# Second normalisation tile by tile, and expert 0's first products for token tile 0 ahead of tile 1

## The chip, the cores and the metric

The kernel runs as one program on the 8 cores of one Trainium2 chip. Each core works on 256 of the 2048 tokens and talks to no other core. The time is the device time in microseconds of the slowest core; profiles are of that core unless another is named.

## What is computed

One transformer block with adaptive layer norm: attention in groups of four tokens, then eight experts, all of them computed for every token and mixed by router weights. Cut to what matters here:

```python
    h = _layernorm(x, axis=-1) * (1 + ca) + sa
    x = x + ga * _L0_attn_ref(h, ...)
    h = _layernorm(x, axis=-1) * (1 + cb) + sb
    x = x + gb * _L0_ffn_ref(h, ...)
...
    def _L0_ffn_ref(hidden_states, w_router, w_gating, w_gate, w_up, w_down):
        # H = 128, E = 8, F = 512
        router_probs = jax.nn.softmax(jnp.einsum('bsh,he->bse', x, w_router), axis=-1)
        gate_weights = jax.nn.softmax(jnp.einsum('bsh,he->bse', x, w_gating) / GATE_TEMP, axis=-1)
        g = jnp.einsum('bsh,ehf->ebsf', x, w_gate)
        u = jnp.einsum('bsh,ehf->ebsf', x, w_up)
        h = jax.nn.silu(g) * u
        expert_out = jnp.einsum('ebsf,efh->ebsh', h, w_down)
        cw = router_probs * gate_weights
        cw = cw / (jnp.sum(cw, axis=-1, keepdims=True) + 1e-09)
        out = jnp.einsum('ebsh,bse->bsh', expert_out, cw)
```

`cb`, `sb` and `gb` are columns of a small product of the condition vector with a weight; everything is float32.

## The kernel before

A core's 256 tokens are two tiles of 128 (`TILES = 2`, `tile(t)`). The five engines have programs of their own, each in the order in which it is written, and meet at semaphores only. SyncE issues all loads at the start: x, the attention weights, `late` (the weights of `gb`, `sb`, `cb`, of the output projection and the router), then the eight experts' weights (`w_raw`, 768 KB each) on one queue.

The stretch that matters lies between attention and the experts. TensorE adds the projection to x in two banks of PSUM (`x1_ps`, line 605, one per tile; `proj_up`). VectorE takes each tile's statistics (`row_stats`, 665), mean and variance (`row_moments`, 671) and adds eps (`row_variance`, 675, one instruction for both tiles). GpSimd raises the two columns to the power of -0.5 (`rstd_of`, 286, one instruction of 128x2) and then computes `cb_one = 1 + cb` (331) and the clipped gate `gb` (299 to 303). ScalarE copies x1 to SBUF (405, when the tile's statistics are taken, since both read the same bank) and the three columns `raw_mods` (407). VectorE subtracts the mean from both tiles (821), then multiplies tile 0 by rstd (824), while ScalarE multiplies tile 1 (410). TensorE transposes both (619, 621); VectorE makes `h2` of tile 0 (829), ScalarE `h2` of tile 1 (413). `h2` is [128 features, 256 tokens], the moving operand of all the experts' products.

TensorE fills its waits with placeholder products whose result nobody reads (`warm`, line 444), in numbers written out by hand: `WARM = {... "x1": 1, "x2": 3, "h2": 2}`; "x2" stand behind the transposes of x1 (614), "h2" behind those of xn.

Then come the experts, in 16 pairs p of 256 hidden columns, two pairs per expert. `up(p)` does two products of 256 tokens for g and two for u (line 459, in `exact`), with the router's logits (507) between g and u of pair 0. ScalarE takes silu(g) (372), VectorE multiplies by u (746, `act_f`), and three pairs later (`LAG`) `down` multiplies with w_down. From expert 3 on, weights and activations are split into a high and a low part, so that each product is three faster ones (464 to 466): ScalarE makes `w_hi` (359), GpSimd `w_lo` (253) while the experts run. ScalarE's first two `w_hi` stand in its program behind the silu of pair 0 and ahead of that of pair 1, and wait for expert 3's weights (`w_in[3]`). VectorE does the router's softmax between the pairs: `route_args` (708 to 715) ahead of pair 0's `act_f`, the rest behind pairs 0, 1 and 2. `u` of pair p waits until `act_f` of pair p-2 is done (`u_free`). The last expert is computed tile by tile (`down_last`, line 453) so that the first half of the output can leave early.

A float32 product shows in the trace as two records of TensorE, a transpose as one.

## Time and profile before

| | |
|---|---|
| time, median of 2 runs | 62.74 us (62.62 to 62.85) |
| the profiled execution | 62.47 us, of which the span on core 0 is 60.8 us |
| spans of the 8 cores | 60.8, 60.6, 59.8, 60.6, 60.1, 60.7, 60.1, 60.5 us |
| granted TensorE clock | 1.000 on every core |
| busy in the span | TensorE 56.2 us (93%), VectorE 33.3, ScalarE 31.8, GpSimd 32.3 |
| chain that ended last | TensorE 79%, DMA 7%, VectorE 6%, the rest under 2% each |

The span runs from the first to the last instruction of the core; the 1.67 us beside it is start and end of the execution. The chain is followed back from the last instruction through what released each step. Engines in the rows: PE is TensorE's products, PEld its weight loads, DVE VectorE, ACT ScalarE, POOL GpSimd. Buffer numbers are left out of names, so g, u, e and m are PSUM banks, and `h` is h2 in this stretch, `x` is x1.

### The profile page before, as it was taken

What the parts mean: (1) busy time and instruction counts of PE and PEld (TensorE: products, weight loads), DVE (VectorE), ACT (ScalarE), POOL (GpSimd) and SP (SyncE); (2) the same over time, 40 slices, a digit from 0 to 9 for tenths busy, and PEclk for the clock granted to TensorE, in tenths of its full rate; (3) what the DMA queues carried; (4) which work ended last, traced back from release to release, by engine and by line L of the source; (5) the groups of instructions that cost most, each with busy time, mean ns of one, the idle gap of its engine ahead of it and who ended that gap; (6) DMA issues with size and microseconds to landing.
All of it is one profiled execution on the core that took longest, in us unless ns stands there. A gap on an engine that the chain in (4) does not pass through costs nothing.

```text
span 60.8 us, 1127 instructions; the slowest of 8 cores (59.8 to 60.8 us)
## 1 busy us (share of the span) xinstructions
PE 56.2 (93%) x382; PEld 52.5 (86%) x382; DVE 33.3 (55%) x95; ACT 31.8 (52%) x63; POOL 32.3 (53%) x52
## 2 busy tenths in 40 slices
PE   2997999999998999999999999999999999999940
PEld 2995999979786988888888999999999999999920
DVE  2063228382665195899014647844877859774630
ACT  4310454193143359989479887675548744712000
POOL 4934943800076000003999999999999990422000
PEclk9999999999999999999999999999999999999999
DMA  0721696999999999999500000000000000000011
GB/s 0 167 98 40 131 221 117 283 316 283 275 328 299 270 324 364 352 340 349 214 0 0 5 0 0 11 0 0 0 5 0 0 0 0 11 0 0 0 43 43
DMA packets 2166, 7.43 MB, mean 122 GB/s; under 512 B 240, under 2 KB 1008, under 8 KB 2160
## 3 DMA queue, kind: packets, MB, share of 16 engines
q1 hardware_dynamic: 2016, 7.29, 40.4%
q8 instruction: 3, 0.05, 0.4%
q10 hardware_dynamic: 144, 0.07, 0.4%
q14 instruction: 3, 0.02, 0.1%
HBM read 7.22 MB, written 0.13 MB: 121 GB/s over the span
## 4 chain that ended last, share of the span: by engine, by line
PE 79%; DMA 7%; DVE 6%; issue 2%; POOL 1%; ACT 1%; SPq 1%; DVEq 0%; ACTq 0%
PE g L459 9%; PE u L459 9%; PE e L459 9%; DMA attn_qk_sb<-attn_qk 7%; PE g L466 4%; PE u L466 4%; PE u L465 4%; PE g L465 4%; PE g L464 4%; PE u L464 4%; PE e L466 3%; PE e L465 3%; PE e L464 3%; PE m L453 3%; PE g L600 3%; PE m L579 2%
## 5 line engine op out<-in xcount | busy, mean ns | idle before, releaser
L253 POOL TENSOR_TENSOR w_lo<-w_raw,w_hi 128x512 fp32r<-128x512 f32 x14 | 17.6, 1285 | 8.9 <-DVE h_lo L850 8.9
L372 ACT ACTIVATE silu_g<-g 128x512 f32<-128x512 f32 x16 | 9.5, 591 | 4.2 <-PE g L466 2.5
L359 ACT ACTIVATE w_hi<-w_raw 128x512 fp32r<-128x512 f32 x14 | 8.3, 621 | 1.1 <-DMA w_raw<-experts 0.9
L746 DVE TENSOR_TENSOR act_f<-silu_g,u 128x512 f32<-128x512 f32 x8 | 5.5, 687 | 5.6 <-issue 2.9
L751 DVE TENSOR_TENSOR act_lo<-u,act_hi 128x512 fp32r<-128x512 f32 x8 | 5.5, 691 | 4.3 <-ACT act_hi L366 4.3
L444 PE MATMUL m<-idle 128*128 128x128 f32 x30 | 6.0, 358 | 1.1 <-DVE idle L771 1.1
L366 ACT ACTIVATE act_hi<-u 128x512 fp32r<-128x512 f32 x8 | 4.8, 597 | 3.9 <-DVE u L746 3.9
L746 DVE TENSOR_TENSOR u<-silu_g,u 128x512 f32<-128x512 f32 x8 | 5.6, 696 | 1.8 <-PE u L466 1.5
L459 PE MATMUL g<-h,w_raw 128*128 128x256 f32 x24 | 6.3, 383 | 0.2 <-ACT h L413 0.2
L464 PE MATMUL g<-h_hi,w_lo 128*128 128x256 f32 x20 | 6.3, 317 | 0.0
L444 PEld LDWEIGHTS m<-idle 128*128 128x128 f32 x30 | 5.4, 266 | 1.1 <-DVE idle L771 1.1
L262 POOL TENSOR_TENSOR acc<-acc,part 128x256 f32<-128x256 f32 x6 | 4.4, 740 | 3.5 <-DVE part L760 3.4
L459 PE MATMUL u<-h,w_raw 128*128 128x256 f32 x24 | 6.2, 382 | 0.0
L459 PE MATMUL e<-act_f,w_raw 128*128 128x256 f32 x24 | 6.2, 378 | 0.0
L466 PE MATMUL g<-h_lo,w_hi 128*128 128x256 f32 x20 | 5.6, 280 | 0.0
L465 PE MATMUL g<-h_hi,w_hi 128*128 128x256 f32 x20 | 5.6, 279 | 0.0
L459 PEld LDWEIGHTS g<-h,w_raw 128*128 128x128 f32 x24 | 4.4, 190 | 0.9 <-ACT h L413 0.4
L459 PEld LDWEIGHTS u<-h,w_raw 128*128 128x128 f32 x24 | 4.5, 190 | 0.6
L286 POOL TENSOR_TENSOR rstd<-var_eps,minus_half 128x2 f32<-128x2 f32 x2 | 1.4, 723 | 6.1 <-DVE var_eps L675 6.1
L459 PEld LDWEIGHTS e<-act_f,w_raw 128*128 128x128 f32 x24 | 4.3, 189 | 0.4
L466 PE MATMUL e<-act_lo,w_hi 128*128 128x256 f32 x16 | 4.5, 280 | 0.0
L466 PE MATMUL u<-h_lo,w_hi 128*128 128x256 f32 x16 | 4.5, 279 | 0.0
(165 smaller groups left out, 127.7 us busy)
## 6 DMA issues: line engine op xcount, KB each, us to landing
w_raw<-experts SPq DMA_DIRECT2D x8, 768.0 KB, 14.8
late_sb<-late SPq DMA_DIRECT2D x1, 264.0 KB, 3.5
attn_qk_sb<-attn_qk SPq DMA_DIRECT2D x1, 192.0 KB, 4.0
attn_v_sb<-attn_v SPq DMA_DIRECT2D x1, 192.0 KB, 3.0
x<-xs SPq DMA_DIRECT2D x1, 132.0 KB, 2.5
mod_a_sb<-mod_a SPq DMA_DIRECT2D x1, 128.0 KB, 3.8
out_t<-acc SPq DMA_DIRECT2D x1, 64.0 KB, 1.6
out_t<-acc ACTq DMA_DIRECT2D x1, 64.0 KB, 1.6
```

The lines of the kernel that those rows point to most:

```text
L253: eng.tensor_tensor(w_lo[:, e - FIRST_SPLIT, m, :], w_raw[:, e, m, :], w_hi[:, e - FIRST_SPLIT, m, :].bitcast(F32), ALU.subtract).then_inc ...
L262: return eng.tensor_tensor(acc[:, :], acc[:, :], part[:, e % 2, :], ALU.add)
L359: act.activation(w_hi[:, e - FIRST_SPLIT, m, :], w_raw[:, e, m, :], ACT.Copy).then_inc(w_hi_done, 1)
L366: act.activation(act_hi[:, p % RING, :], u_ps[p % 2][:, :], ACT.Copy).then_inc(hi_done, 1)
L372: act.activation(silu_g[:, p % 2, :], g_ps[p % 2][:, :], ACT.Silu).then_inc(silu_done, 1)
L444: pe.matmul(bank[:, 0:P], idle[:, :], idle[:, :], start=True, stop=True)
L459: return pe.matmul(out, w_raw[:, e, m, tile(chunk)], moving, start=first, stop=end)
L464: pe.matmul(out, w_lo[:, e - FIRST_SPLIT, m, tile(chunk)], hi, start=first, stop=False)
L465: pe.matmul(out, w_hi[:, e - FIRST_SPLIT, m, tile(chunk)], hi, start=False, stop=False)
L466: return pe.matmul(out, w_hi[:, e - FIRST_SPLIT, m, tile(chunk)], lo, start=False, stop=end)
L746: dve.tensor_tensor(out, silu_g[:, p % 2, :], u_ps[p % 2][:, :], ALU.mult).then_inc(act_done, 1)
L751: dve.tensor_tensor(act_lo[:, p % RING, :], u_ps[p % 2][:, :], act_hi[:, p % RING, :].bitcast(F32), ALU.subtract).then_inc(lo_done, 1)
```

## The change

Statistics, moments, variance and pow of the second normalisation are done tile by tile: GpSimd has two pows of 128x1, and tile 1's statistics stand behind tile 0's variance on VectorE. The mean is subtracted and rstd multiplied in one instruction of VectorE for each tile. TensorE transposes tile 0, runs the two "h2" placeholders, then transposes tile 1. ScalarE now makes h2 of tile 0 and VectorE h2 of tile 1. `cb_one` moves from GpSimd to ScalarE, which reads the column from PSUM and adds one. The first pair (`up_first`) is computed as g and u of tile 0, then g and u of tile 1, in products of 128 tokens; the logits follow behind them. The first normalisation keeps its order.

```diff
@@ -280,10 +280,10 @@
 
         @block.gpsimd
         def _(pool):
-            def rstd_of(i):
-
-                pool.wait_ge(var_ready, i + 1)
-                pool.tensor_tensor(rstd[:, :], var_eps[:, :], minus_half[:, :], ALU.pow).then_inc(rstd_ready, 1)
+            def rstd_of(rows, ready):
+
+                pool.wait_ge(var_ready, ready)
+                pool.tensor_tensor(rstd[:, rows], var_eps[:, rows], minus_half[:, rows], ALU.pow).then_inc(rstd_ready, 1)
 
             links = [0]
 
@@ -326,9 +326,9 @@
             pool.wait_ge(ident_set, 1)
             pool.tensor_tensor(out_b_rep[:, :], idle[:, :], col(OUT_B).to_broadcast([P, P]), ALU.add)
             pool.tensor_tensor(ga_diag[:, :], ident[:, :], gates[:, 0:1].to_broadcast([P, D]), ALU.mult).then_inc(gate_ready, 1)
-            rstd_of(1)
+            for t in range(TILES):
+                rstd_of(slice(t, t + 1), 2 + t)
             pool.wait_ge(mod_b_raw, 1)
-            pool.tensor_scalar(cb_one[:, :], raw_mods[:, CB:CB + 1], 1.0, None, ALU.add).then_inc(cb_ready, 1)
             gate(GB).then_inc(gb_ready, 1)
 
             pool.wait_ge(cw_ready, 1)
@@ -405,12 +405,12 @@
                 act.activation(x1[:, t, :], x1_ps[t], ACT.Copy).then_inc(x1_ready, 1)
             act.wait_ge(mod_b_up, 1)
             act.activation(raw_mods[:, GB:CB + 1], mod_b_ps[:, 0:3 * P:P], ACT.Copy).then_inc(mod_b_raw, 1)
-            act.wait_ge(rstd_ready, 2)
-            act.wait_ge(centred, TILES)
-            act.activation(xn[:, 1, :], xn[:, 1, :], ACT.Copy, scale=rstd[:, 1:2]).then_inc(x2_by_act, 1)
+            act.wait_ge(small_set, 1)
+            act.activation(cb_one[:, :], mod_b_ps[:, 2 * P:2 * P + 1], ACT.Identity, bias=zero_one[:, 1:2]).then_inc(cb_ready, 1)
+            act.wait_ge(mod_b_raw, 1)
             act.wait_ge(cb_ready, 1)
-            act.wait_ge(x2T_up, 2)
-            act.activation(h2[:, tile(1)], x2T_ps[1][:, 0:P], ACT.Identity, scale=cb_one[:, :], bias=raw_mods[:, SB:SB + 1]).then_inc(h2_by_act, 1)
+            act.wait_ge(x2T_up, 1)
+            act.activation(h2[:, tile(0)], x2T_ps[0][:, 0:P], ACT.Identity, scale=cb_one[:, :], bias=raw_mods[:, SB:SB + 1]).then_inc(h2_by_act, 1)
             for p in range(PAIRS):
                 if SPLIT_PAIR < p <= IN_PARTS:
                     high(p - 1)
@@ -493,6 +493,18 @@
                     last = three(u_ps[p % 2][:, c * N:(c + 1) * N], e, 1, first + c, moving)
                 last.then_inc(u_up, 1)
 
+            def up_first():
+                for t in range(TILES):
+                    pe.wait_ge((h2_by_act, h2_by_dve)[t], 1)
+                    for m, bank in ((0, g_ps[0]), (1, u_ps[0])):
+                        for c in range(2):
+                            last = exact(bank[:, c * N + t * P:c * N + (t + 1) * P], 0, m, c, h2[:, tile(t)], True, True)
+                        if t == TILES - 1:
+                            last.then_inc((g_up, u_up)[m], 1)
+                for t in range(TILES):
+                    last = pe.matmul(logits_ps[:, t * 2 * E:(t + 1) * 2 * E], h2[:, tile(t)], w_rg, start=True, stop=True)
+                last.then_inc(logits_up, 1)
+
             def up(p):
                 e, first = p // PAIRS_E, 2 * (p % PAIRS_E)
                 if p % PAIRS_E == 0:
@@ -502,10 +514,6 @@
                 for c in range(2):
                     last = exact(g_ps[p % 2][:, c * N:(c + 1) * N], e, 0, first + c, h2[:, :], True, True)
                 last.then_inc(g_up, 1)
-                if p == 0:
-                    for t in range(TILES):
-                        last = pe.matmul(logits_ps[:, t * 2 * E:(t + 1) * 2 * E], h2[:, tile(t)], w_rg, start=True, stop=True)
-                    last.then_inc(logits_up, 1)
                 u_free(p)
                 for c in range(2):
                     last = exact(u_ps[p % 2][:, c * N:(c + 1) * N], e, 1, first + c, h2[:, :], True, True)
@@ -615,15 +623,16 @@
             last.then_inc(x1T_up, 1)
             warm(WARM["x2"], score_ps)
 
-            pe.wait_ge(x2_by_dve, 1)
-            pe.transpose(x2T_ps[0][:, 0:P], xn[:, 0, :], ident[:, :]).then_inc(x2T_up, 1)
-            pe.wait_ge(x2_by_act, 1)
-            pe.transpose(x2T_ps[1][:, 0:P], xn[:, 1, :], ident[:, :]).then_inc(x2T_up, 1)
-            warm(WARM["h2"], u_ps[0])
-            pe.wait_ge(h2_by_act, 1)
-            pe.wait_ge(h2_by_dve, 1)
+            for t in range(TILES):
+                pe.wait_ge(x2_ready, t + 1)
+                pe.transpose(x2T_ps[t][:, 0:P], xn[:, t, :], ident[:, :]).then_inc(x2T_up, 1)
+                if t == 0:
+                    warm(WARM["h2"], u_ps[0])
             for p in range(IN_PARTS + LAG):
-                if p < FIRST_SPLIT * PAIRS_E:
+                if p == 0:
+                    pe.wait_ge(w_in[0], 16)
+                    up_first()
+                elif p < FIRST_SPLIT * PAIRS_E:
                     up(p)
                 elif p < PAIRS:
                     up_split(p)
@@ -658,21 +667,18 @@
                 ins.then_inc(dve_link, 1)
                 dve.wait_ge(dve_link, links[0])
 
-            def row_stats(rows, ready, counts):
-
-                for t in range(TILES):
-                    dve.wait_ge(ready, counts[t])
-                    dve.bn_stats(stats[:, t, :], rows[t]).then_inc(stats_done, 1)
-
-            def row_moments(i):
-
-                for t in range(TILES):
-                    dve.wait_ge(stats_done, i * TILES + t + 1)
-                    dve.bn_aggr(moments[:, t, :], stats[:, t, :]).then_inc(moments_done, 1)
-
-            def row_variance(i):
-                dve.wait_ge(moments_done, (i + 1) * TILES)
-                dve.tensor_scalar(var_eps[:, :], moments[:, :, 1], LN_EPS, None, ALU.add).then_inc(var_ready, 1)
+            def row_stats(t, rows):
+
+                dve.bn_stats(stats[:, t, :], rows).then_inc(stats_done, 1)
+
+            def row_moments(t, ready):
+
+                dve.wait_ge(stats_done, ready)
+                dve.bn_aggr(moments[:, t, :], stats[:, t, :]).then_inc(moments_done, 1)
+
+            def row_variance(rows, ready):
+                dve.wait_ge(moments_done, ready)
+                dve.tensor_scalar(var_eps[:, rows], moments[:, rows, 1], LN_EPS, None, ALU.add).then_inc(var_ready, 1)
 
             def key_times_query(k_at, q_at, out):
 
@@ -813,20 +822,20 @@
             dve.wait_ge(oT_up, 2)
             dve.tensor_scalar(oT[:, tile(1)], oT_ps[1][:, 0:P], b_v[:, :], None, ALU.add).then_inc(oT_by_dve, 1)
 
-            row_stats(x1_ps, proj_up, (1, 2))
-            row_moments(1)
-            row_variance(1)
+            for t in range(TILES):
+                dve.wait_ge(proj_up, t + 1)
+                row_stats(t, x1_ps[t])
+                row_moments(t, TILES + t + 1)
+                row_variance(slice(t, t + 1), TILES + t + 1)
             for t in range(TILES):
                 dve.wait_ge(x1_ready, t + 1)
-                dve.tensor_scalar(xn[:, t, :], x1[:, t, :], moments[:, t, 0:1], None, ALU.subtract).then_inc(centred, 1)
-            dve.wait_ge(centred, TILES)
-            dve.wait_ge(rstd_ready, 2)
-            dve.tensor_scalar(xn[:, 0, :], xn[:, 0, :], rstd[:, 0:1], None, ALU.mult).then_inc(x2_by_dve, 1)
+                dve.wait_ge(rstd_ready, 2 + t)
+                dve.tensor_scalar(xn[:, t, :], x1[:, t, :], moments[:, t, 0:1], rstd[:, t:t + 1], ALU.subtract, ALU.mult).then_inc(x2_ready, 1)
 
             dve.wait_ge(cb_ready, 1)
             dve.wait_ge(mod_b_raw, 1)
-            dve.wait_ge(x2T_up, 1)
-            dve.tensor_scalar(h2[:, tile(0)], x2T_ps[0][:, 0:P], cb_one[:, :], raw_mods[:, SB:SB + 1], ALU.mult, ALU.add).then_inc(h2_by_dve, 1)
+            dve.wait_ge(x2T_up, 2)
+            dve.tensor_scalar(h2[:, tile(1)], x2T_ps[1][:, 0:P], cb_one[:, :], raw_mods[:, SB:SB + 1], ALU.mult, ALU.add).then_inc(h2_by_dve, 1)
 
             dve.wait_ge(x1T_up, 1)
             dve.tensor_copy(acc[:, :], x1T_ps).then_inc(acc_set, 1)
```

The hunks left out rename semaphores (`x2_ready` for `centred`, `x2_by_act`, `x2_by_dve`) and call the same helpers for the first normalisation with both tiles.

TensorE between the x1 transposes and the second pair, before (u0<-idle are the "h2" placeholders; here the buffers have their numbers):

```order
L444 MATMUL m1<-idle 128x128 x3
L619 MATMUL m0<-ident,xn 128x128 [waits x2_by_dve]
L621 MATMUL g1<-ident,xn 128x128 [waits x2_by_act]
L444 MATMUL u0<-idle 128x128 x2
L459 MATMUL g0<-h2,w_raw 128x256 [waits w_in0,h2_by_dve,h2_by_act]
L459 MATMUL g0<-h2,w_raw 128x256
L507 MATMUL m1<-late_sb,h2 128x16 x2
L459 MATMUL u0<-h2,w_raw 128x256 x2
```

And in the changed kernel:

```order
L444 MATMUL m1<-idle 128x128 x3
L628 MATMUL m0<-ident,xn 128x128 [waits x2_ready]
L444 MATMUL u0<-idle 128x128 x2
L628 MATMUL g1<-ident,xn 128x128 [waits x2_ready]
L459 MATMUL g0<-h2,w_raw 128x128 [waits h2_by_act,w_in0]
L459 MATMUL g0<-h2,w_raw 128x128
L459 MATMUL u0<-h2,w_raw 128x128 x2
L459 MATMUL g0<-h2,w_raw 128x128 [waits h2_by_dve]
L459 MATMUL g0<-h2,w_raw 128x128
L459 MATMUL u0<-h2,w_raw 128x128 x2
L505 MATMUL m1<-late_sb,h2 128x16 x2
```

The "h2" placeholders move from behind tile 1's transpose to ahead of it; the first product waits for h2 of tile 0 alone, and the logits move behind all products of the pair.

VectorE from the statistics of the second normalisation to h2, before:

```order
L665 BN_STATS stats<-e0 128x6 [waits proj_up]
L665 BN_STATS stats<-e1 128x6 [waits proj_up]
L671 BN_AGGR moments<-stats 128x2 [waits stats_done] x2
L675 TENSOR_SCALAR var_eps<-moments 128x2 [waits moments_done]
L821 TENSOR_SCALAR xn<-x1,moments 128x128 [waits x1_ready] x2
L824 TENSOR_SCALAR xn<-xn,rstd 128x128 [waits rstd_ready,centred]
L829 TENSOR_SCALAR h2<-m0,cb_one,raw_mods 128x128 [waits x2T_up,mod_b_raw,cb_ready]
```

And in the changed kernel:

```order
L672 BN_STATS stats<-e0 128x6 [waits proj_up]
L677 BN_AGGR moments<-stats 128x2 [waits stats_done]
L681 TENSOR_SCALAR var_eps<-moments 128x1 [waits moments_done]
L672 BN_STATS stats<-e1 128x6 [waits proj_up]
L677 BN_AGGR moments<-stats 128x2 [waits stats_done]
L681 TENSOR_SCALAR var_eps<-moments 128x1 [waits moments_done]
L833 TENSOR_SCALAR xn<-x1,moments,rstd 128x128 [waits rstd_ready,x1_ready] x2
L838 TENSOR_SCALAR h2<-g1,cb_one,raw_mods 128x128 [waits x2T_up,mod_b_raw,cb_ready]
```

Tile 0's mean and variance now stand ahead of tile 1's statistics, each tile has one instruction between x1 and xn, and VectorE's h2 is made of tile 1, from bank g1.

ScalarE from the x1 copies to the first silu, before:

```order
L405 ACTIVATE x1<-e0 128x128 [waits stats_done]
L405 ACTIVATE x1<-e1 128x128 [waits stats_done]
L407 ACTIVATE raw_mods<-u1 128x3 [waits mod_b_up]
L410 ACTIVATE xn<-xn,rstd 128x128 [waits centred,rstd_ready]
L413 ACTIVATE h2<-g1,raw_mods,cb_one 128x128 [waits x2T_up,cb_ready]
```

And in the changed kernel:

```order
L405 ACTIVATE x1<-e0 128x128 [waits stats_done]
L405 ACTIVATE x1<-e1 128x128 [waits stats_done]
L407 ACTIVATE raw_mods<-u1 128x3 [waits mod_b_up]
L409 ACTIVATE cb_one<-u1,zero_one 128x1 [waits small_set]
L413 ACTIVATE h2<-m0,raw_mods,cb_one 128x128 [waits x2T_up,cb_ready,mod_b_raw]
```

The scaling of xn, which waited for rstd, is gone from ScalarE; `cb_one` stands in its place, and h2 is made of tile 0, from bank m0.

## Rows read from the trace of the kernel before

**Rows 1.** Busy time by stretch: stretch, length, engines, granted clock, DMA share, GB/s.

```profile
19.40:33.20 13.80, 13.79 (x69) 12.14 (x69) 7.39 (x30) 10.38 (x21) 4.90 (x5) 1.00 0.74 252
33.20:56.50 23.30, 23.30 (x189) 22.96 (x188) 15.54 (x25) 14.01 (x25) 18.37 (x19) 1.00 0.01 2
```

**Rows 2.** The chain that ended last, core 0: start, length, what.

```profile
16.91 0.18 DVE var_eps L675
17.16 0.74 POOL rstd L286
17.99 0.33 DVE xn L824
...
21.85 0.86 PE g L459 x4
...
52.32 0.12 PE u L464
```

**Rows 3.** Timeline of TensorE, core 0: start, length, instruction, records, idle before.

```profile
17.05 0.41 PE L614 MATMUL e<-ident,x 128*128 128x128 f32 x2
17.30 0.83 PE L444 MATMUL m<-idle 128*128 128x128 f32 x6
18.37 0.33 PE L619 MATMUL m<-ident,xn 128*128 128x128 f32 x1 [0.23 <-DVE xn L824]
18.53 0.27 PE L621 MATMUL g<-ident,xn 128*128 128x128 f32 x1
...
19.41 1.13 PE L459 MATMUL g<-h,w_raw 128*128 128x256 f32 x4 [0.16 <-ACT h L413]
20.38 0.52 PE L507 MATMUL m<-late_sb,h 128*128 128x16 f32 x4
...
21.69 1.03 PE L459 MATMUL g<-h,w_raw 128*128 128x256 f32 x4
```

**Rows 4.** Timeline of all engines, core 0, second normalisation to h2.

```profile
15.76 0.30 DVE L665 BATCH_NORM_STATS2 stats<-e 128x6 f32<-128x128 f32 x1
...
16.36 0.30 DVE L665 BATCH_NORM_STATS2 stats<-e 128x6 f32<-128x128 f32 x1 [0.31 <-PE e L605]
...
16.69 0.28 ACT L405 ACTIVATE x<-e 128x128 f32<-128x128 f32 x1 [0.33 <-DVE stats L665]
...
17.03 0.17 ACT L407 ACTIVATE raw_mods<-u 128x3 f32<-128x3 f32 x1
...
17.86 0.23 POOL L331 TENSOR_SCALAR cb_one<-raw_mods 128x1 f32<-128x1 f32 x1
...
18.84 0.41 DVE L829 TENSOR_SCALAR h<-m,cb_one,raw_mods 128x128 f32<-128x128 f32 x1 [0.53 <-PE g L621]
18.90 0.46 ACT L413 ACTIVATE h<-g,raw_mods,cb_one 128x128 f32<-128x128 f32 x1 [0.58 <-PE g L621]
```

**Rows 5.** One line, the first normalisation: ns min/median/max, first and last start.

```profile
L786 DVE TENSOR_SCALAR xn<-x,moments,rstd x2: 341/343/345, 5.2 to 5.4; 128x128 f32<-128x128 f32 x2
```

**Rows 6.** The last expert's final products, by line, and TensorE's timeline there.

```profile
L453 PEld LDWEIGHTS m<-act_f,w_raw x16: 187/192/192, 56.3 to 58.0; 128*128 128x128 f32 x16
...
56.40 1.95 PE L453 MATMUL m<-act_f,w_raw 128*128 128x128 f32 x16
```

**Rows 7.** Timeline, core 0: the router's first operation, act_f of pair 0, GpSimd's last split.

```profile
20.93 0.19 DVE L708 TENSOR_REDUCE r_peak<-m 128x4 f32<-128x32 f32 x1 [1.35 <-PE m L507]
...
22.20 0.69 DVE L746 TENSOR_TENSOR act_f<-silu_g,u 128x512 f32<-128x512 f32 x1
...
48.80 0.73 POOL L346 TENSOR_TENSOR h2w_lo<-h2w,h2w_hi 128x256 fp32r<-128x256 f32 x1
```

**Rows 8.** Timeline of core 6: ScalarE's split of expert 3, act_f of pair 1, u of pair 3.

```profile
22.17 0.63 ACT L359 ACTIVATE w_hi<-w_raw 128x512 fp32r<-128x512 f32 x1 [1.67 <-DMA w_raw<-experts]
...
24.35 0.69 DVE L746 TENSOR_TENSOR act_f<-silu_g,u 128x512 f32<-128x512 f32 x1 [1.58 <-ACT silu_g L372]
...
25.34 1.03 PE L459 MATMUL u<-h,w_raw 128*128 128x256 f32 x4
```

More of the change, by code:

```diff
@@ L209, in adaln_block @@
             sem("q_up"), sem("k_up"), sem("q_done"), sem("prod_done"), sem("scores_up"), sem("arg_ready"), sem("exp_done"), sem("probs_ready"), sem("v_up"))
-        pv_done, oT_up, oT_by_act, oT_by_dve, proj_up, x1_ready, centred, x2_by_act, x2_by_dve, x2T_up, h2_by_act, h2_by_dve = (
-            sem("pv_done"), sem("oT_up"), sem("oT_by_act"), sem("oT_by_dve"), sem("proj_up"), sem("x1_ready"), sem("centred"), sem("x2_by_act"), sem("x2_by_dve"),
+        pv_done, oT_up, oT_by_act, oT_by_dve, proj_up, x1_ready, x2_ready, x2T_up, h2_by_act, h2_by_dve = (
+            sem("pv_done"), sem("oT_up"), sem("oT_by_act"), sem("oT_by_dve"), sem("proj_up"), sem("x1_ready"), sem("x2_ready"),
             sem("x2T_up"), sem("h2_by_act"), sem("h2_by_dve"))
@@ L316, in _ @@
             then(pool.memset(pick[:, :, :], 0.0))
-            rstd_of(0)
+            rstd_of(slice(0, TILES), 1)
             pool.wait_ge(xn_ready, TILES)
@@ L772, in _ @@
             dve.memset(cwT[:, :].bitcast(F32), 0.0).then_inc(cwT_cleared, 1)
-            row_stats([x[:, tile(t)] for t in range(TILES)], x_in, (16, 16))
+            dve.wait_ge(x_in, 16)
+            for t in range(TILES):
+                row_stats(t, x[:, tile(t)])
             dve.wait_ge(c_exp_done, 1)
             dve.tensor_scalar(c_silu[:, :], c_exp[:, :], 1.0, None, ALU.add).then_inc(c_link, 1)
-            row_moments(0)
+            for t in range(TILES):
+                row_moments(t, t + 1)
             dve.wait_ge(c_link, 1)
             dve.reciprocal(c_silu[:, :], c_silu[:, :]).then_inc(c_link, 1)
-            row_variance(0)
+            row_variance(slice(0, TILES), TILES)
             dve.wait_ge(c_link, 2)
@@ L814, in _ @@
             dve.tensor_scalar(oT[:, tile(1)], oT_ps[1][:, 0:P], b_v[:, :], None, ALU.add).then_inc(oT_by_dve, 1)
-            row_stats(x1_ps, proj_up, (1, 2))
-            row_moments(1)
-            row_variance(1)
+            for t in range(TILES):
+                dve.wait_ge(proj_up, t + 1)
+                row_stats(t, x1_ps[t])
+                row_moments(t, TILES + t + 1)
+                row_variance(slice(t, t + 1), TILES + t + 1)
             for t in range(TILES):
                 dve.wait_ge(x1_ready, t + 1)
-                dve.tensor_scalar(xn[:, t, :], x1[:, t, :], moments[:, t, 0:1], None, ALU.subtract).then_inc(centred, 1)
-            dve.wait_ge(centred, TILES)
-            dve.wait_ge(rstd_ready, 2)
-            dve.tensor_scalar(xn[:, 0, :], xn[:, 0, :], rstd[:, 0:1], None, ALU.mult).then_inc(x2_by_dve, 1)
+                dve.wait_ge(rstd_ready, 2 + t)
+                dve.tensor_scalar(xn[:, t, :], x1[:, t, :], moments[:, t, 0:1], rstd[:, t:t + 1], ALU.subtract, ALU.mult).then_inc(x2_ready, 1)
             dve.wait_ge(cb_ready, 1)
             dve.wait_ge(mod_b_raw, 1)
-            dve.wait_ge(x2T_up, 1)
-            dve.tensor_scalar(h2[:, tile(0)], x2T_ps[0][:, 0:P], cb_one[:, :], raw_mods[:, SB:SB + 1], ALU.mult, ALU.add).then_inc(h2_by_dve, 1)
+            dve.wait_ge(x2T_up, 2)
+            dve.tensor_scalar(h2[:, tile(1)], x2T_ps[1][:, 0:P], cb_one[:, :], raw_mods[:, SB:SB + 1], ALU.mult, ALU.add).then_inc(h2_by_dve, 1)
             dve.wait_ge(x1T_up, 1)
```

## The prediction

> **What bounds the kernel now.** I read the table by stretches first. From 19.4 us to 56.5 us TensorE is busy without a hole: 13.79 of 13.80 us and 23.30 of 23.30 us, at a granted clock of 1.00, which is its level of 2.4 GHz [rows 1]. So from the first product of expert 0 on, the end of the kernel is the start of that product plus TensorE's own work, as long as nobody makes TensorE wait later. Next the chain of waits, for what lies ahead of that product: var_eps on VectorE (16.91), pow on GpSimd (17.16 to 17.90), the scaling on VectorE (17.99), the transposes (18.37), h2 on ScalarE (18.90 to 19.36), the product at 19.41 [rows 2 to 4]. The reader is to see that this chain is serial, with both token tiles in it at once, and that it sets the start. Then TensorE's own line in the same stretch: it isn't empty there, it runs placeholder products [rows 3]. They matter below.
>
> **The terms, on core 0's clock.**
>
> 1. Statistics. Tile 0's statistics start at 15.76 and end 0.30 later, at 16.06 [rows 4]. Before, var_eps ended at 17.08, 0.42 after the end of tile 1's statistics (16.36 + 0.30) [rows 2, 4]. The same 0.42 for tile 0 alone gives var_eps of tile 0 at 16.48. VectorE is in order, so tile 1's statistics now stand behind it: 16.40 for 16.36, and its var_eps ends at 17.12 for 17.08. Cost for tile 1: 0.04 us. ScalarE copies x1 of tile 1 when those statistics are done, so its copy goes from 16.69 to 16.73, and with it the two x1 transposes and the three placeholders behind them.
>
> 2. Pow on GpSimd, the unknown price. Two columns take 0.73 us; one column has no row. Its bounds: 0.23 us, which a plain 128x1 operation takes on GpSimd [rows 4], and 0.73 us, no saving at all. I take 0.73, the nearest row, since it is the same operation; how its time divides between the columns no row says. A start 0.08 after var_eps, as now, gives rstd of tile 0 at 17.29 and, queued behind it, rstd of tile 1 at 18.01; with 0.23, at 16.79 and 17.43. A small GpSimd operation takes 0.23 us though it has one column [rows 4]. [...]
>
> 3. Normalising in one instruction. VectorE's form with both scalars takes 0.34 us on this shape [rows 5], and starts 0.10 after GpSimd. Tile 0 is ready at 17.29 + 0.10 + 0.34 = 17.73, tile 1 at 18.01 + 0.10 + 0.34 = 18.45. Two subtractions on VectorE and a scaling on ScalarE go; both lay in time in which the engine waited for rstd or are replaced here.
>
> 4. The transposes, where most of tile 0's lead is lost. TensorE is in order. Behind the x1 transposes (17.05) stand three placeholders, six records of 0.11 us from 17.30 on; the next thing can begin at 17.97 [rows 3], and with the 0.04 of step 1 at 18.01. Tile 0's transpose was at 18.37; its data are now ready at 17.73, but it runs at 18.01 and ends at 18.28. So 0.36 us is gained here, not 0.64. Two placeholders follow (four records, 0.44 us), so tile 1's transpose runs at 18.57; its data are there at 18.45. It ends at 18.84, for 18.80 before. This is why the dear pow costs nothing: it would have to be 0.06 us dearer per piece to be felt by that transpose, and some 0.3 us before the products felt it.
>
> 5. h2. ScalarE now takes tile 0: 0.10 after the transpose, 0.46 long [rows 4], so 18.38 to 18.84. The first product starts 0.05 later, at 18.89. It was 19.41 [rows 3]: **0.52 us gained**, because the product waited for the end of tile 1's transpose at 18.80 (18.53 + 0.27) and now waits for the end of tile 0's at 18.28: 0.36 from step 4, and 0.16 since tile 1's transpose followed tile 0's by that much. cb_one moves from GpSimd to ScalarE: one more small activation behind raw_mods (17.03, 0.17 us) [rows 4], done by 17.5, where ScalarE waits until 18.38 anyway: nothing. The gate's operations on GpSimd queue behind two pows, half a microsecond later; their reader, the first combining of an expert's output, is far away.
>
> 6. VectorE makes h2 of tile 1: 18.84 + 0.14 + 0.41 = 19.39. TensorE needs it once tile 0's four products are done, at 18.89 + 0.97 = 19.86. Not waited for; 0.47 in hand.
>
> 7. The products of the first pair. Before: four products of 256 columns and two of logits, from 19.41 to the next pair at 21.69, 2.28 us [rows 3]. Now: eight products of 128 columns, 16 records. The last stage of this kernel has just that, 16 records of 128x128 on w_raw; the whole group lasts 1.95 us, and with the last record taken at 0.27, as the transpose in [rows 3], the other 15 steps are 0.112 each [rows 6]. So 16 x 0.112 = 1.79 against 8 x 0.216 = 1.73 (a group of four is 0.86 long [rows 2]): cost 0.06 us. Twice as many weight loads, but hidden, as they are there. The pair after starts at 18.89 + 2.28 + 0.06 = 21.23, for 21.69.
>
> Sum: 0.52 - 0.06 = 0.46 us earlier. In the products stage the old run has one more 0.1 us step where logits give way to products; in the new order logits stand last and give way once as well, so nothing is taken for that. The small steps between engines are known to some 0.05 us, so I say **0.5 us**.
>
> **A rule against the change.** The trace shows weight loads of 192 ns running under the products of 128 columns at a pace of 0.11 us [rows 6]. The Trainium skill (TensorE: Matmul & The Clock Gate, The mechanism) says that a weight load overlaps with a product in flight only when the row groups differ; all loads here use all rows, so by it load and product would take turns (rival C). The rows disagree with it.
>
> **Is the gain kept to the end?** Three things don't move with TensorE.
> - The router. Its logits now stand behind all eight products: before, VectorE started on them 0.55 after the first logits product (20.38 to 20.93) [rows 3, 7]; now that product is at 18.89 + 0.10 + 1.79 = 20.78, so VectorE starts at 21.33, 0.40 later, and the first act_f behind it ends at 22.20 + 0.40 + 0.69 = 23.29. TensorE wants it for u of pair 2, three groups of 0.86 after pair 1 began: 21.23 + 2.59 = 23.82. In hand 0.53: hidden.
> - Expert 3's weights. ScalarE stands in a wait for their DMA ahead of the silu of pair 1, and the DMA doesn't come sooner. On core 6 the weights come at 22.17, act_f of pair 1 ends at 24.35 + 0.69 = 25.04, and TensorE needs it at 25.34 [rows 8]. With 0.46 us less, TensorE waits there about 0.2 us. Core 6 spans 60.1, 0.7 less than core 0, so it doesn't set the time.
> - GpSimd's w_lo, paced by itself: its last piece, h2w_lo, ends at 49.53 [rows 7], its reader is at 52.32 [rows 2]. 2.8 in hand.
>
> **The forecast.** The profiled execution took 62.47 us (span 60.8). Less 0.5 that is 62.0. The median of the runs is 62.74, 0.27 above that execution; less 0.5, **62.2 us**, 0.8% faster. A measurement of this kernel can tell about 2%, 1.25 us, from no change; this is under it.
>
> **The rivals.**
> - A: the gain is kept (62.2). For it the 23.30 of 23.30 us busy, and the time in hand at each place above. 62%.
> - B: it is partly given back at the weights' DMA: on the core that ends last, expert 3's weights come as late as on core 6, or the fixed times above are late by 0.2 to 0.3. Then 0.2 us is left, 62.5. For it: the DMA share is still 0.74 in that stretch [rows 1] and cores differ in when the weights land; against: the core that ends last is one whose products start late, so its weights are early for it. 22%.
> - C, slower: loads and products of 128 columns take turns, 0.19 + 0.11 = 0.30 us each. 16 of them take 4.8 for 1.73: 3.1 lost, less 0.52 won, 65.3 us. By the rule of the Trainium skill named above this is what would happen. It turns into a loss from (1.73 + 0.52)/16 = 0.14 us per record. Against it stand 16 such records at 0.11 in this same trace. 2%. A weaker form, 0.19 us each (the load alone as pace): 3.0 for 1.73, 0.8 lost, 63.5. 4%.
> - D: the tile by tile order does nothing: GpSimd's second pow or VectorE's order delays tile 1 by over 0.5 us, so that TensorE waits between the tiles. With pow at 1.0 us or more per column. 62.7. 6%.
> - E: more is won, 0.8 us, if the placeholders ahead of the transposes run shorter than I read. 61.9. 4%.
>
> The range from 61.8 to 62.8 holds A, B, D, E and the spread of the runs around their median (62.62 to 62.85). Faster by over 2% needs 1.25 us, more than the whole wait that I see: 3%. Slower by over 2% is C in its full form and the unforeseen: 3%. The rest, 94%, is within 2%.
>
> **What would show it.** In the changed profile: tile 0's transpose about 0.3 us earlier, directly behind the placeholders, tile 1's at its old time; h2 of tile 0 ending near 18.84 on core 0's clock; the first product 0.5 us earlier; its 16 records in about 1.8 us with no idle between tiles; the router's first operation 0.4 us later; TensorE with no hole after. Wrong would be: a hole before u of pair 2 or 3, a pow of one column above 0.8 us, or a record pace above 0.12.

## The result, and the profile after

The changed kernel takes 62.19 us (median of 25 runs, 61.74 to 64.16), the kernel before 62.64 us in the same comparison (24 runs, 62.32 to 63.15). The ratio is 0.9924, with a 95% interval of 0.9899 to 0.9949: 0.48 us or 0.8% faster, between 0.32 and 0.63 us; the two medians themselves are 0.45 us apart. The profiled execution of the changed kernel was a disturbed one, in which cores 2 and 3 came to this part 2 us later than the others, so I read core 4, the longest of the other six.

The spans of cores in the changed kernel (span, mean granted clock):

```profile
core 0: 60.0 us, clock 1.000
...
core 2: 62.4 us, clock 1.000
core 3: 62.1 us, clock 1.000
core 4: 60.3 us, clock 1.000
```

The cores don't start the second normalisation at the same moment. So I set every time against the start of tile 0's statistics, row `stats` at 15.76 in [rows 4], and write +3.65 for 3.65 us later. By that measure the eight cores of one profiled execution agree within 0.02 us at the products, in all profiles but one (named in the last section). Core 4 of the changed kernel, all engines, answering to [rows 3] and [rows 4]:

```profile
15.64 0.30 DVE L672 BATCH_NORM_STATS2 stats<-e 128x6 f32<-128x128 f32 x1
...
16.26 0.29 DVE L672 BATCH_NORM_STATS2 stats<-e 128x6 f32<-128x128 f32 x1
16.42 1.16 POOL L286 TENSOR_TENSOR rstd<-var_eps,minus_half 128x1 f32<-128x1 f32 x2 [4.23 <-DVE var_eps L681]
...
17.11 0.34 DVE L833 TENSOR_SCALAR xn<-x,moments,rstd 128x128 f32<-128x128 f32 x1 [0.15 <-POOL rstd L286]
...
17.19 0.83 PE L444 MATMUL m<-idle 128*128 128x128 f32 x6
...
17.86 0.27 PE L628 MATMUL m<-ident,xn 128*128 128x128 f32 x1
...
18.25 0.46 ACT L413 ACTIVATE h<-m,raw_mods,cb_one 128x128 f32<-128x128 f32 x1 [1.01 <-PE m L628]
...
18.41 0.27 PE L628 MATMUL g<-ident,xn 128*128 128x128 f32 x1
...
18.83 0.41 DVE L838 TENSOR_SCALAR h<-g,cb_one,raw_mods 128x128 f32<-128x128 f32 x1 [0.79 <-PE g L628]
18.85 0.68 PE L459 MATMUL g<-h,w_raw 128*128 128x128 f32 x4 [0.17 <-ACT h L413]
...
20.71 0.52 PE L505 MATMUL m<-late_sb,h 128*128 128x16 f32 x4
...
21.08 1.11 PE L459 MATMUL g<-h,w_raw 128*128 128x256 f32 x4
21.27 0.19 DVE L714 TENSOR_REDUCE r_peak<-m 128x4 f32<-128x32 f32 x1 [1.70 <-PE m L505]
...
22.03 1.03 PE L459 MATMUL u<-h,w_raw 128*128 128x256 f32 x4
...
22.54 0.69 DVE L752 TENSOR_TENSOR act_f<-silu_g,u 128x512 f32<-128x512 f32 x1
```

Read it from the top: the normalised tile 0 is ready at 17.45, its transpose starts at 17.86, when TensorE's six placeholder records are done, and its h2 ends at 18.71. The first product runs at 18.85, while h2 of tile 1 is only being started. The first product is at +3.21 for +3.65 before; pair 1 is at +5.44 for +5.93.

The same stretches as in [rows 1], core 4 after (stretch, length, busy time of PE, PEld, DVE, ACT and POOL, granted clock, DMA share, GB/s):

```profile
19.40:33.20 13.80, 13.80 (x78) 12.34 (x77) 7.85 (x31) 10.69 (x22) 5.10 (x5) 1.00 0.70 237
33.20:56.50 23.30, 23.30 (x191) 22.98 (x190) 15.46 (x26) 13.48 (x24) 18.05 (x18) 1.00 0.01 2
```

TensorE has no hole in either, at the same clock, as before. From the start of pair 1 to the end of the span it is 39.11 to 39.22 us on the eight cores, for 39.05 to 39.11 before. So the gain is made ahead of pair 1: pair 1 starts 0.49 us earlier, 0.09 us goes again behind its start, and 0.40 us reaches the end.

### The profile page after: what moved, and what is told of

Its sections match the earlier page's. It is cut to its first block, busy times and chain, and to the rows that moved or that the text cites. A ratio compares the mean times of both kernels' runs of the same rounds, so it can differ in the third digit from the quotient of the medians.

```text
span 62.4 us, 1143 instructions; the slowest of 8 cores (59.5 to 62.4 us)
## 1 busy us (share of the span) xinstructions
PE 57.6 (92%) x390; PEld 54.1 (87%) x390; DVE 33.5 (54%) x95; ACT 31.3 (50%) x63; POOL 32.5 (52%) x52
## 4 chain that ended last, share of the span: by engine, by line
PE 81%; DMA 7%; DVE 4%; issue 1%; ACT 1%; SPq 1%; ACTq 0%; DVEq 0%
PE g L459 9%; PE u L459 8%; PE e L459 8%; DMA attn_qk_sb<-attn_qk 7%; PE g L466 4%; PE u L466 4%; PE u L465 4%; PE g L465 4%; PE g L464 4%; PE u L464 4%; PE m L444 3%; PE e L466 3%; PE e L465 3%; PE e L464 3%; PE m L453 3%; PE g L608 3%
## 5 line engine op out<-in xcount | busy, mean ns | idle before, releaser
L459 PE MATMUL g<-h,w_raw 128*128 128x256 f32 (+1 forms) x28 | 6.5, 355 | 0.2 <-ACT h L413 0.2
L459 PE MATMUL u<-h,w_raw 128*128 128x256 f32 (+1 forms) x28 | 6.4, 349 | 0.0
L286 POOL TENSOR_TENSOR rstd<-var_eps,minus_half 128x1 f32<-128x1 f32 (+1 forms) x3 | 1.9, 618 | 5.7 <-DVE var_eps L681 5.7
```

Source lines behind the costliest of these rows:

```text
L459: return pe.matmul(out, w_raw[:, e, m, tile(chunk)], moving, start=first, stop=end)
```

## The experiments

Each kernel was compared with the kernel before on the same chip. Two of the three chips ran TensorE at 0.81 of its clock for the later part of the kernel, and there the kernel before took 67.3 us (more on this in the last section). All that the change touches lies ahead of that part, so that differences in us can be read on either; the relative positions of the eight cores tell more than the ratios.

**One half alone: the normalisation.** The first pair waits for both tiles and runs as before, 256 columns wide; a second hunk, left out here, puts the logits back between its g and u.

```
 for p in range(IN_PARTS + LAG):
     if p == 0:
-        pe.wait_ge(w_in[0], 16)
-        up_first()
-    elif p < FIRST_SPLIT * PAIRS_E:
+        pe.wait_ge(h2_by_act, 1)
+        pe.wait_ge(h2_by_dve, 1)
+    if p < FIRST_SPLIT * PAIRS_E:
         up(p)
```

> The changed kernel with the first pair computed for both tiles at once again (products of 256 tokens, logits between g and u); the tile by tile normalisation stays. Seen from the start of tile 0's statistics, the first product was at +3.65 us before and is at +3.21 in the changed kernel. My theory: the lead of tile 0 is worth nothing without a product that uses it. Tile 1's transpose ends at +3.04, h2 of tile 1 at +3.60, the product at +3.65 to +3.74; the time is that of before, 0.0 (from -0.05 to +0.1 us). Rival: the gain comes from the shorter chain itself (one instruction for the normalisation, cb_one off GpSimd), then some 0.4 us of the 0.48 stay.

Measured: 67.41 us for 67.31, ratio 1.0021 (0.9989 to 1.0053). Core 6, all engines, around h2:

```profile
15.27 0.30 DVE L676 BATCH_NORM_STATS2 stats<-e 128x6 f32<-128x128 f32 x1
...
18.45 0.41 DVE L842 TENSOR_SCALAR h<-g,cb_one,raw_mods 128x128 f32<-128x128 f32 x1 [0.79 <-PE g L632]
18.97 1.10 PE L459 MATMUL g<-h,w_raw 128*128 128x256 f32 x4 [0.65 <-ACT h L413]
```

The product is at +3.70: it waits for tile 1, whose h2 ends at 18.86. Tile 0's h2 is ready 0.52 us earlier and has no reader. Alone, this half gives nothing.

**The other half alone: the pair.** The kernel before, with both tiles normalised together as it was, and the first pair computed for tile 0 ahead of tile 1 (the function `up_first` of the change, its two waits exchanged, since there VectorE makes tile 0's h2).

> The kernel before, with nothing but the first pair computed tile 0 ahead of tile 1, logits behind. My theory: tile 0's h2 follows its transpose at +2.94 by 0.14 and 0.41 us, so the first product is at +3.54 to +3.63 for +3.65, and the pair itself takes 0.05 less; 0.05 to 0.15 us faster than before, far from the 0.48 of the whole change. Rival: the split pair is the gain, and the normalisation in tiles adds nothing; then 0.4 to 0.5 us faster than before.

Measured: 67.33 us for 67.31, ratio 1.0004 (0.9969 to 1.0039). Core 4:

```profile
15.67 0.30 DVE L674 BATCH_NORM_STATS2 stats<-e 128x6 f32<-128x128 f32 x1
...
18.75 0.41 DVE L838 TENSOR_SCALAR h<-m,cb_one,raw_mods 128x128 f32<-128x128 f32 x1 [0.53 <-PE g L629]
18.82 0.46 ACT L413 ACTIVATE h<-g,raw_mods,cb_one 128x128 f32<-128x128 f32 x1 [0.58 <-PE g L629]
19.31 0.68 PE L459 MATMUL g<-h,w_raw 128*128 128x128 f32 x4
```

The two tiles' h2 end within 0.12 us of each other (19.16 and 19.28), so the order of tiles has nothing to use; the product is at +3.64. The 16 records in place of eight cost nothing that the time shows either. The 0.05 to 0.15 us that were expected didn't come: the product is 0.01 us earlier, and starts 0.15 us behind tile 0's h2.

**Between the halves: tile by tile only from the scaling on.** Statistics and pow of both tiles as one, all else as in the changed kernel.

```
-    for t in range(TILES):
-        rstd_of(slice(t, t + 1), 2 + t)
+    rstd_of(slice(0, TILES), 2)
```

On VectorE the moments and one var_eps come behind both tiles' statistics, and both scalings wait for that one rstd.

> The changed kernel with statistics, variance and pow for both tiles together, as before; all else as changed (one instruction for each xn, tile 0 ahead, split first pair). Times are from the start of tile 0's statistics. My theory: the lead comes from having tile 0's rstd before tile 1's statistics are through. Without it rstd is ready at +2.13, xn of tile 0 at +2.57, its transpose at +2.62, the first product at +3.60 (it was +3.65 before and is +3.21 in the changed kernel) and the second pair at +5.83 (before +5.93): 0.1 us faster than before and 0.38 slower than the changed kernel. Rival: fusing subtraction and scaling and moving cb_one are what pays; then the first product is below +3.35.

Measured: 63.17 us for 62.99, ratio 1.0024 (0.9964 to 1.0083). Core 0:

```profile
16.55 0.30 DVE L671 BATCH_NORM_STATS2 stats<-e 128x6 f32<-128x128 f32 x1
...
18.79 0.60 DVE L833 TENSOR_SCALAR xn<-x,moments,rstd 128x128 f32<-128x128 f32 x2 [0.92 <-POOL rstd L286]
...
19.19 0.33 PE L627 MATMUL m<-ident,xn 128*128 128x128 f32 x1 [0.26 <-DVE xn L833]
...
20.24 0.68 PE L458 MATMUL g<-h,w_raw 128*128 128x128 f32 x4 [0.17 <-ACT h L412]
```

The scaling starts at +2.24, for +1.47 in the changed kernel, and the product is at +3.69, where the kernel before has +3.65. The expectation had +3.60 and 0.1 us faster than before, and neither came; the transpose is where it was expected, +2.64 for +2.62, and the step from h2 to the product takes 0.14 us here too. With the two experiments above this closes the account: the gain is tile 0's lead, it is made by statistics and pow of tile 0 alone, and it needs a product that uses it. Normalising in one instruction and the move of `cb_one` are in this kernel and in the one with the whole pair, and bring nothing there by themselves; whether the gain needs them was not tried.

**The second pow, made later.** One or two more pows of one column between the two of the change.

```
 rstd_of(slice(t, t + 1), 2 + t)
+if t == 0:
+    for i in range(1):        # 2 in the second kernel
+        pool.tensor_tensor(spare[:, i:i + 1], var_eps[:, 0:1], minus_half[:, 0:1], ALU.pow)
```

> The changed kernel with one more pow of 128x1 on GpSimd between the two of the normalisation, its result read by nobody: 0.58 us more ahead of tile 1's rstd. My theory: tile 1 has that much in hand. Its transpose moves from +2.77 to about +3.03, still ahead of the first product, which stays at +3.21, and tile 1's products follow without a hole; the time is that of the changed kernel (0.0 to 0.05 us worse). Rival: the second pow is on the path, and the time is 0.3 us or more worse than the changed kernel's.

> The same with two more pows, 1.16 us. My theory: now tile 1's transpose is ready only at +3.61, and since TensorE is in order the first product of tile 0 waits behind it: +3.72 for +3.21, 0.5 us worse than the changed kernel, so no faster than before. It shows where the changed order turns into a loss: at about 0.75 us more ahead of tile 1. Rival: something else holds tile 1 and the two runs differ from one another by less than 0.2 us.

Measured: one more, 62.84 us for 62.99, ratio 0.9993 (0.9953 to 1.0034); two more, 62.95 us, ratio 1.0011 (0.9974 to 1.0049). Core 0 with one more:

```profile
16.04 0.30 DVE L676 BATCH_NORM_STATS2 stats<-e 128x6 f32<-128x128 f32 x1
...
17.37 0.55 POOL L334 TENSOR_TENSOR spare<-var_eps,minus_half 128x1 f32<-128x1 f32 x1
...
18.95 0.33 PE L632 MATMUL g<-ident,xn 128*128 128x128 f32 x1
...
19.26 0.68 PE L463 MATMUL g<-h,w_raw 128*128 128x128 f32 x4
```

and core 4 with two more:

```profile
16.21 0.30 DVE L676 BATCH_NORM_STATS2 stats<-e 128x6 f32<-128x128 f32 x1
...
17.54 1.06 POOL L334 TENSOR_TENSOR spare<-var_eps,minus_half 128x1 f32<-128x1 f32 x2
...
19.62 0.33 PE L632 MATMUL g<-ident,xn 128*128 128x128 f32 x1 [0.47 <-DVE xn L837]
19.79 0.62 PE L463 MATMUL g<-h,w_raw 128*128 128x128 f32 x4
```

With one, tile 1's transpose is 0.14 later (+2.91 for +2.77) and the product stays at +3.21 (19.26 less 16.04 is 3.22). With two, the transpose is at +3.41, and the product, behind it in TensorE's order, at +3.58: 0.37 later. So a rival of the kind of D is real at 1.1 us more of pow, and was far from the changed kernel. The time with one more pow missed its expectation all the same: it is that of the kernel before, not that of the changed kernel. Both kernels lost about 0.35 us behind pair 1: 39.5 to 39.7 us to the end for 39.1 to 39.2 on the cores whose weights were in time. That is taken up below.

**The placeholders.** In the changed kernel tile 0's transpose waits 0.41 us for placeholder products. Three edits on them:

```
 pe.transpose(x2T_ps[t][:, 0:P], xn[:, t, :], ident[:, :]).then_inc(x2T_up, 1)
-                if t == 0:
-                    warm(WARM["h2"], u_ps[0])
+            warm(WARM["h2"], u_ps[0])
```

> The changed kernel with the two placeholder products behind tile 1's transpose, as before, and not between the two transposes. My theory: tile 1's transpose moves from +2.77 to about +2.45, and nothing waits for it, so the first product stays at +3.21; if the 0.14 us between the end of h2 of tile 0 and the product (0.05 before) come from the transpose that now stands just ahead of the product, the product is at +3.12 and the time 0.09 better than that of the changed kernel. So 0.48 to 0.57 us faster than before. Rival: tile 1's transpose so late holds the products up; then the gain over the changed kernel is 0.2 or more.

Measured: 66.89 us for 67.31, ratio 0.9938 (0.9912 to 0.9964). Core 0:

```profile
15.43 0.30 DVE L671 BATCH_NORM_STATS2 stats<-e 128x6 f32<-128x128 f32 x1
...
17.89 0.33 PE L628 MATMUL g<-ident,xn 128*128 128x128 f32 x1
18.04 0.46 ACT L413 ACTIVATE h<-m,raw_mods,cb_one 128x128 f32<-128x128 f32 x1 [1.01 <-PE m L628]
...
18.64 0.68 PE L459 MATMUL g<-h,w_raw 128*128 128x128 f32 x4
```

Tile 1's transpose comes 0.31 us earlier (+2.46 for +2.77), and the product stays at +3.21, 0.14 behind the end of tile 0's h2. The two placeholders that stand between the tiles cost nothing; what counts is what stands ahead of tile 0.

```
-WARM = {"start": 8, "h": 2, "k": 1, "x1": 1, "x2": 3, "h2": 2}
+WARM = {"start": 8, "h": 2, "k": 1, "x1": 1, "x2": 1, "h2": 2}     # the second kernel: "x2": 0, "h2": 0
```

> The changed kernel with one placeholder product instead of three ahead of the transposes of xn. My theory: these placeholders and not the data hold tile 0's transpose at +2.22; its data are there at +1.82. The transpose moves to +1.88, tile 1's to about +2.45, the first product to +2.87, 0.34 earlier than in the changed kernel; 0.8 us faster than before, if what comes later doesn't hold it. Rival 1: the placeholders pay for themselves by the clock; with 0.3 us of idle more the granted clock falls to the lower of its two levels in the products and the time is a microsecond or more worse. Rival 2: the weights' DMA and the router take the gain back; then the first product is earlier, but a hole opens in TensorE before u of pair 2 or 3, and less than 0.15 us is left over the changed kernel.

> The changed kernel without the placeholders around the transposes of xn (three ahead, two between). With one ahead the first product came to +2.92. My theory: then the data bound tile 0's transpose, and taking the rest away gives nothing more: transpose at +1.87, product at +2.92, second pair at +5.14, 0.75 us faster than before; the granted clock in the products is what it is with placeholders. Rival: the placeholders hold the clock; TensorE is idle for most of 0.9 us here, the granted clock falls to the lower level at or behind the first products, and the time is a microsecond or more worse.

Measured: one placeholder in place of three ahead of the transposes, 66.52 us for 67.31, ratio 0.9895 (0.9814 to 0.9976). No placeholder there nor between the transposes, 62.44 us for 62.99, ratio 0.9935 (0.9879 to 0.9991): 0.41 us faster than before (0.06 to 0.76), where 0.75 had been expected. Core 3 with one:

```profile
15.26 0.30 DVE L672 BATCH_NORM_STATS2 stats<-e 128x6 f32<-128x128 f32 x1
...
16.73 0.35 DVE L833 TENSOR_SCALAR xn<-x,moments,rstd 128x128 f32<-128x128 f32 x1 [0.15 <-POOL rstd L286]
...
17.13 0.33 PE L628 MATMUL m<-ident,xn 128*128 128x128 f32 x1
...
18.18 0.68 PE L459 MATMUL g<-h,w_raw 128*128 128x128 f32 x4
```

Tile 0's transpose now follows its data (17.08) by 0.05, and the product is at +2.92: 0.29 us more. With none the product is at +2.92 too, since the data are the bound. The clock was not what the placeholders bought here: with none, TensorE was busy for only 2.46 of the 3.00 us from 17 to 20 us on core 0, and its granted clock stayed 1.00 there and 1.000 in the mean of every core. But in that kernel the gain isn't whole at the end on three cores. Core 6:

```profile
23.13 1.15 ACT L359 ACTIVATE w_hi<-w_raw 128x512 fp32r<-128x512 f32 x2 [2.71 <-DMA w_raw<-experts]
...
24.81 1.13 PE L459 MATMUL g<-h,w_raw 128*128 128x256 f32 x4 [0.68 <-ACT silu_g L372]
```

ScalarE waits 2.71 us for expert 3's weights, its silu_g comes behind them, and TensorE stands 0.68 us ahead of pair 3. Core 1 has 0.80 us there, core 4 is held by 0.2 us, and core 6 spans 60.6, the longest of that run. That is rival B's mechanism, on a core where these weights are there at +7.84; on core 4 of the changed kernel they come at 21.88, +6.24, and no hole appears. So at the full clock a gain over the changed kernel was not shown in the time.

**The changed kernel and the version with one placeholder, on one chip,** with two kernels meant for the 0.35 us that the extra pows lost: their scratch tile of 16 bytes stands behind `rstd` and moves every buffer behind it. One kernel has two pows more with the scratch as the last buffer, the other the scratch in its place and no instruction more.

```
 rstd = sb("rstd", [P, TILES])
+spare = sb("spare", [P, 4])      # scratch alone; in the other kernel this line stands behind acc
```

> The changed kernel with two more pows, as in the run with two more, but their scratch columns are the last buffer in SBUF instead of standing behind rstd. In that earlier run the first product was at +3.58 from tile 0's statistics and the second pair at +5.74, 0.30 later than in the changed kernel, but from there to the end it took 39.55 us for 39.2, and so did the run with one more pow. My theory: the extra 0.35 us has nothing to do with the pows; the 16 bytes of scratch moved every buffer behind them, and the split products then ran at 0.119 instead of 0.118 us. With the scratch last: second pair at +5.74, 39.2 from there to the end, 0.2 us faster than before. Rival: extra work on GpSimd slows TensorE later, by whatever it delays; then 39.55 again.

> The changed kernel with only the unused 16 bytes a partition behind rstd, no further instruction. My theory of the buffers' places: first product at +3.21 and second pair at +5.44 as in the changed kernel, then 39.55 us to the end for 39.2, so 0.35 us slower than the changed kernel. Rival: extra work on GpSimd was the cause, then nothing changes, 39.2.

> The changed kernel itself, on the chip of the other three, so that they are compared with it and not only with the kernel before. First product at +3.21, second pair at +5.44, 39.2 us from there to the end, ratio to before 0.992, as in its first measurement; on a chip that grants a lower clock in the products the same 0.48 us and a ratio nearer to 1.

> The changed kernel with one placeholder ahead of the transposes for three, on the same chip as the changed kernel. My theory: first product at +2.92, second pair at +5.14, 39.2 to the end on the cores whose expert weights are in time: 0.3 us faster than the changed kernel and 0.78 faster than before. Rival, which the run without placeholders showed on one core: where expert 3's weights come late, TensorE waits ahead of pair 3 for up to 0.7 us, that core ends last, and in the median over executions less than 0.2 us over the changed kernel is left.

Measured, for 67.32 us before: two pows with the scratch last 67.18 (0.9963, 0.9925 to 1.0), scratch alone 66.78 (0.9914, 0.9885 to 0.9943), the changed kernel 66.84 (0.9891, 0.9849 to 0.9933), one placeholder 66.56. The last has no ratio of its own; its median is 0.28 us under that of the changed kernel on this chip, of eight and seven executions that overlap (65.95 to 66.75, 66.40 to 67.05), with its product at +2.92 again. On the two chips with the lower clock it is the fastest version, some 0.3 us under the changed kernel and 0.8 under the one before; at the full clock it was not timed. With two pows and the scratch last, the second pair was at +5.74 on six cores, as expected; with the scratch alone it was at +5.44.

On the 0.35 us the profiles of this chip gave no answer: 43.6 to 44.2 us from pair 1 to the end with the scratch alone, 43.7 to 44.0 without, all at the lower clock. At the full clock the rows of the one-more-pow kernel show where it sits, in every split product rather than in one wait. One line of its page's groups (busy, mean ns of one, idle):

```profile
L469 PE MATMUL g<-h_hi,w_hi 128*128 128x256 f32 x20 | 5.6, 282 | 0.0
```

and the same group in the changed kernel:

```profile
L465 PE MATMUL g<-h_hi,w_hi 128*128 128x256 f32 x20 | 5.6, 279 | 0.0
```

From start to start the split products are 0.120 us apart in the first and 0.118 in the second, and there are 168 of them, which makes the 0.35 us. Two things speak for the buffers' new place: the loss is as large with one pow more as with two, and in the executions without a profile the cores of this chip that kept the full clock have spans of 59.7 to 60.7 us with the scratch alone (12 spans, mean 60.3), of 59.1 to 60.0 without it (8 spans, mean 59.7). A span also holds all that lies ahead of the experts, and none of these cores has rows, so whether the buffers' place or GpSimd's extra work does it stays open.

## Why the prediction was right, and where it was off

The forecast of 62.2 us and its mechanism (A, the gain is kept) hold: 0.48 us by time, where 0.46 was the sum. That 62.2 was met to 0.01 us is in part luck: it was reckoned from a median of 62.74, where 24 runs gave 62.64, and with the sum rounded up to 0.5. The prediction also held that 1.25 us is the least that can be told from no change; with some 25 runs of each the interval is 0.15 us to either side. By its steps:

1. **Statistics.** Tile 1's start +0.62 (16.26), forecast +0.64; var_eps of tile 0 ends +0.70, forecast +0.72. As forecast.
2. **Pow was over-priced.** One column takes 0.58 us each, two in 1.16, where 0.73 was taken, between the bounds of 0.23 and 0.73. The dearer end made tile 0 ready at +1.97; it was ready at +1.81. By step 4 this changed nothing, and the run with one more pow shows that the dearer price would have changed nothing either: two pows at 0.73 would bring tile 1 0.30 us later, and 0.55 us later left the product where it was. What bounds this room is that the first product stands behind tile 1's transpose in TensorE's order, which the run with two more pows shows and the step doesn't say.
3. **The scaling** takes 0.34 us, 0.11 after rstd. As forecast.
4. **Placeholders hold tile 0's transpose.** Forecast +2.25 and +2.81 for the two transposes, measured +2.22 and +2.77. The run with one placeholder shows the cause: the transpose goes to +1.87. Rival E looked for a bigger gain at this place by shorter placeholders; they were not shorter, but their number is what held back 0.29 us.
5. **From h2 to the product was mis-sized.** h2 of tile 0 ends at +3.07 (forecast +3.08), but the product starts 0.14 later, not 0.05. So 0.44 us is won there, not 0.52. It isn't tile 1's transpose, which stands just ahead in TensorE's order: with the placeholders moved behind it the 0.14 remains. It is 0.15 too where VectorE makes tile 0's h2 (the pair alone), and 0.11 with the whole pair. In the kernel before it was 0.05 behind the later of two h2's and 0.16 behind the earlier. Why is open.
6. **h2 of tile 1** ends at +3.60 (19.24), and TensorE needs it at 19.82: 0.58 in hand, forecast 0.47.
7. **The products.** 16 records in 1.86 us (18.85 to 20.71), forecast 1.89 with the first step; the pace is 0.112 each. The one step of 0.1 us where logits give way to products moved, as argued, and stands now in g of pair 1, which takes 0.95 us (21.08 to 22.03) for 0.86 [rows 2]. So the start of pair 1, 0.49 us earlier, shows too much, and u of pair 1 is the place to compare: +6.39 for +6.79, 0.40 earlier. From the first product to there it takes 3.18 us for 3.14: the split pair costs 0.04, forecast 0.06.

So 0.44 less 0.04 is 0.40 us at u of pair 1, against a sum of 0.46, and the one term of the sum that failed is the step from h2 to the product. The 0.48 of the times, with its interval of 0.32 to 0.63, can't tell the two apart.

**What came after.** The router's first operation is at +5.63 for +5.17 [rows 7], 0.46 later where 0.40 was forecast; its act_f ends at 23.23, and TensorE wants it at 23.75: 0.52 in hand, forecast 0.53. On the cores with late weights, the forecast wait of 0.2 us wasn't seen in the changed kernel's run, and was seen in three others (0.23 us with one more pow, 0.50 and 0.61 with two, 0.68 and 0.80 with no placeholder), all on one chip. It stands one group ahead of where the forecast put it: at g of pair 3, which needs the silu of pair 1, and not at u of pair 3. With no placeholder, core 4 had its weights at +7.21 and g of pair 3 at +8.90, 1.69 later; in the changed kernel g of pair 3 comes at +8.98, so by my estimate weights later than +7.3 would hold it, and the latest of its eight cores has them at +6.99. So rival B is a matter of which core gets its weights late in an execution, and it bites harder the earlier TensorE comes.

Rival C is out: the 16 records run at 0.112 us each, below its turning point of 0.14. By the Trainium skill (TensorE: Matmul & The Clock Gate, The mechanism) a weight load overlaps with a product in flight only when the row groups differ, by which the change would have cost those 3.1 us; the trace of the changed kernel disagrees, with all 16 records and their loads in 1.86 us. The same section also has a load go ahead when it targets the background weight buffer, and with that the trace agrees.

## What to carry to other kernels

Splitting a serial chain by tiles pays only if both ends are split: the slow step ahead (here statistics and pow) and the reader behind (here the first products); either alone gave 1.00. When a step comes earlier, look at what stands ahead of it in its engine's own order, filler above all: trimming it here brought the first product 0.29 us forward, which the time showed on the chips with the lower clock only. And a gain on the critical engine shortens its lead over the DMAs, so look for the cores where the next transfer is late.

## What the hardware showed besides

**A lower granted clock under full load.** On two of the chips TensorE's clock was 1.00 until 26 to 29 us and then fell to 0.81 for the rest, between its levels of 1.2 and 2.4 GHz, while TensorE was busy without a hole before and after. In the profile with two pows and the scratch last, cores 4 and 5 had 0.81 from 6 us on, with their first product at +3.68 for the others' +3.58. The changed kernel there, core 2 (columns as above):

```profile
20.00:26.00 6.00, 6.00 (x35) 5.41 (x34) 4.48 (x19) 5.57 (x12) 0.00 (x0) 1.00 1.02 324
...
34.00:56.00 22.00, 22.00 (x156) 21.52 (x155) 12.81 (x21) 12.36 (x23) 16.20 (x16) 0.81 0.01 2
```

In 22.00 us it does 156 records, where core 4 in the run with one placeholder did 180, at the full clock in the same execution as slower neighbours:

```profile
core 0: 64.1 us, clock 0.892
...
core 4: 59.6 us, clock 1.000
core 5: 59.6 us, clock 1.000
```

That is 4.5 us between cores with equal work, nine times the change under study. The Trainium skill (TensorE: Matmul & The Clock Gate, Seeing it yourself) tells of a peak-current limiter that takes a whole die to 13/16 of the clock, 1.95 GHz, once three of its cores run dense matmuls. The size agrees with 0.81; that a whole die falls together doesn't agree with cores 4 and 5 here, and on the first chip all eight cores kept 1.00 with the same work. What decides between chips and between pairs of cores no run here shows.

**Times that I had not expected.** GpSimd's pow takes 0.73 us for two columns and 0.58 for one, so most of it is paid per instruction. And a difference of 3 ns in the mean of a record, as between the two rows of split products above, went with 0.35 us at the end, most of the gain of the change.
